# A two-layer graph network on one core: first layer by three exact products, statistics and row sums moved

## What was changed

- From the second graph on, Z is three fp32r products on split operands. The centered tiles are split into three pieces (ScalarE makes the first, VectorE the other two) during C4 of the graph before, the weights once, during C1 of the first graph. Each tile's cross product goes to a bank of its own (Zx), which ScalarE scales into cross_sb; VectorE joins both in one operation of 512 columns, where before ScalarE and VectorE evicted 256 columns each.
- The sums and the squares of the next graph's x are taken by ScalarE between the evictions of C2 instead of by VectorE.
- The weight row sums are taken from H instead of the adjacency slot, six between the tiles of C1 and two behind; a slot is free after its mask. The masks that were taken in A move to Z.
- W1 tiles 0 and 1 both stand ahead of the last C2 quarter.
- Two subtractions on VectorE become scalar_tensor_tensor operations.

```diff
-C4_MASKS = (0, 2, 4, 5)
-Z_MASKS = (1, 3, 5)
-A_MASKS = (1,)
-X_STATS = (2, 5, 8, 8)
+C4_MASKS = (0, 2, 4, 6)
+Z_MASKS = (1, 3, 5, 7)
+C1_SUMS = 6
...
+            def step_z(b, i):
+                take_bank(b, "Zx", i)
+                if i % 2 == 0:
+                    pe.wait_ge(cD_ready, pair(b - 1, i // 2))
+                for f in range(FT):
+                    last = nc.tensor.matmul(acc("Zx", i)[:, :], pieces[2][f][:, i, :], w0_sb[:, 2, f, :],
+                                            start=(f == 0), stop=(f == FT - 1))
+                last.then_inc(acc_full, 1)
+                take_bank(b, "Z", i)
+                for h in range(2):
+                    for f in range(FT):
+                        last = nc.tensor.matmul(acc("Z", i)[:, :], pieces[h][f][:, i, :], w0_sb[:, h, f, :],
+                                                start=(h == 0 and f == 0), stop=(h == 1 and f == FT - 1))
+                last.then_inc(acc_full, 1)
...
                 step_w1(b, 0, first)
+                step_w1(b, 1, False)
                 step_c2(b, C2_LAST)
...
+            def make_z_low(b, i):                       # ScalarE
+                nc.scalar.activation(cross_sb[:, i % 2, :], acc("Zx", i)[:, :], ACT.Copy,
+                                     scale=z_cross[:, i:i + 1]).then_inc(z_low_ready, 1)
+            def sum_x(b, i):
+                nc.scalar.activation(y_sb[:, i % 2, :], x_sb[:, i, :], ACT.Copy, scale=-1.0 / (16 * F),
+                                     accum_out=x_nm[:, i:i + 1]).then_inc(x_summed, 1)
+            def square_x(b, i):
+                nc.scalar.activation(y_sb[:, i % 2, :], x_sb[:, i, :], ACT.Square, scale=1.0 / 16, bias=x_nm[:, i:i + 1],
+                                     accum_out=x_var[:, i:i + 1]).then_inc(x_squared, 1)
...
-                for n in range(C2_LAST):
+                if more:
+                    for i in range(5):
+                        sum_x(b + 1, i)
+                make_u_hi(b, 0)
+                if more:
+                    for i in range(5, NT):
+                        sum_x(b + 1, i)
+                    for i in range(3):
+                        square_x(b + 1, i)
+                make_u_hi(b, 1)
+                if more:
+                    for i in range(3, NT):
+                        square_x(b + 1, i)
+                for n in range(2, C2_LAST):
                     make_u_hi(b, n)
...
             def mask_rows(b, i):                        # VectorE
                 nc.vector.tensor_scalar(H[:, i, :], adj_in[:, i % SLOTS, :], 0.0, None, ALU.not_equal).then_inc(H_set, 1)
+            def sum_d(b, i):
+                nc.vector.scalar_tensor_tensor(out=d_scrap, in0=H[:, i, :].bitcast(F32), scalar=1.0, in1=wrow[:, :],
+                                               op0=ALU.mult, op1=ALU.mult, accum_out=d_sum[:, i:i + 1]).then_inc(d_summed, 1)
+            def split_c(b, q):
+                nc.vector.scalar_tensor_tensor(out=rest, in0=raw, scalar=0.0, in1=top, op0=ALU.max,
+                                               op1=ALU.subtract).then_inc(cL_ready, 1)
+                nc.vector.scalar_tensor_tensor(out=cT[2][:, 2 * q:2 * q + 2, :], in0=rest.bitcast(F32), scalar=-HALF,
+                                               in1=top, op0=ALU.mult, op1=ALU.add).then_inc(cD_ready, 1)
...
                     invert_count(b, e)
                     if e >= 1:
                         make_g_lo(b, "C1", e - 1)
-                    if e == NT // 2:
-                        invert_d(b)
+                    if e < C1_SUMS:
+                        if first and e == 0:
+                            split_w0()
+                            dve.wait_ge(w0_ready, 2)
+                        sum_d(b, e)
                 make_g_lo(b, "C1", NT - 1)
+                for i in range(C1_SUMS, NT):
+                    sum_d(b, i)
+                invert_d(b)
```

More of the change, by code:

```diff
@@ L51, in acc_order @@
     parts = [(c, f) for c in range(chunks) for f in range(FT)]
-    order = [("Z", i) for i in range(NT)] + [("A", i) for i in range(NT)] + [("C1", i) for i in range(NT)]
+    order = [(key, i) for i in range(NT) for key in ("Zx", "Z")] + [("A", i) for i in range(NT)] + [("C1", i) for i in range(NT)]
     order += [("C2", n) for n in range(len(parts) - 1)]
@@ L94, in build @@
     assert PAIRS % TP_BANKS == 0 and 4 * F <= 1024 and NT % SLOTS == 0 and D == 512
-    assert len(C4_MASKS + Z_MASKS + A_MASKS) == NT
+    assert len(C4_MASKS + Z_MASKS) == NT and F == 256
     with ExitStack() as ctx:
@@ L113, in build @@
         s_sb = sb("s_sb", [P, NT, F])
-        zb = sb("zb", [P, NT, F + 1])
+        cT_raw = sb("cT_raw", [P, NT, FT, P])
+        PIECE = F + 2
         tiles_at = nc.sbuf_base
[L117 to L123, removed]
+        tiles_sb = sb("tiles_sb", [P, NT, 3 * PIECE], F32R)
+        plain_sb = shared("plain_sb", [P, NT, 3 * PIECE], F32, tiles_at)
+        pieces = [[tiles_sb[:, :, h * PIECE + f * P:h * PIECE + (f + 1) * P] for f in range(FT)] for h in range(3)]
+        cT = [tiles_sb[:, :, h * PIECE:h * PIECE + F] for h in range(3)]
+        v_lo = tiles_sb[:, :, 0:F]
+        v_hi = tiles_sb[:, :, 2 * PIECE:2 * PIECE + F]
+        v_hi1 = tiles_sb[:, :, 2 * PIECE:2 * PIECE + F + 2]
+        v_ones = tiles_sb[:, :, 2 * PIECE + F:2 * PIECE + F + 2]
+        zab = plain_sb[:, :, 0:2 * PIECE].rearrange("p i (h s) -> p i h s", h=2)
         za = plain_sb[:, :, 0:F]
-        c0 = plain_sb[:, :, 2 * F:3 * F]
+        zb1 = plain_sb[:, :, PIECE:PIECE + F + 1]
+        z_ones = plain_sb[:, :, PIECE + F:PIECE + F + 1]
+        c0 = plain_sb[:, :, 0:F]
         g_sb = sb("g_sb", [P, NT, 2, F], F32R)
-        w0_sb = sb("w0_sb", [P, FT, 2 * F])
+        w0_sb = sb("w0_sb", [P, 3, FT, 2 * F], F32R)
         w1_sb = sb("w1_sb", [P, 3, FT, D], F32R)
@@ L143, in build @@
         beta_cols = shared("beta_cols", [P, DT, P], F32, cross_at)
+        t_at = nc.sbuf_base
         t_sb = sb("t_sb", [P, 2, D])
+        d_scrap = t_sb[:, :, :].rearrange("p j d -> p (j d)")
+        w0_raw = shared("w0_raw", [P, FT, 2 * F], F32, t_at)
         y_sb = sb("y_sb", [P, 2, F])
@@ L155, in build @@
         x_mean = sb("x_mean", [P, NT])
+        x_nm = sb("x_nm", [P, NT])
+        x_var = sb("x_var", [P, NT])
+        minus16 = sb("minus16", [P, NT])
+        c_main = sb("c_main", [P, NT])
+        c_cross = sb("c_cross", [P, NT])
+        z_main = sb("z_main", [P, NT])
+        z_cross = sb("z_cross", [P, NT])
         x1_st = sb("x1_st", [P, NT, 6])
@@ L218, in build @@
         d_ready = sem("d_ready")
-        za_ready = sem("za_ready")
+        z_low_ready = sem("z_low_ready")
+        z_scaled = sem("z_scaled")
+        cH_ready = sem("cH_ready")
+        cL_ready = sem("cL_ready")
+        cD_ready = sem("cD_ready")
+        x_summed = sem("x_summed")
+        x_squared = sem("x_squared")
+        w0H_ready = sem("w0H_ready")
+        w0_rest = sem("w0_rest")
+        w0_ready = sem("w0_ready")
         deg_guarded = sem("deg_guarded")
@@ L322, in _ @@
                 if i < len(C4_MASKS):
-                    sp.wait_ge(adj_used, tile(0, i))
+                    sp.wait_ge(H_set, tile(0, i))
                     load_adj(0, SLOTS + i)
@@ L338, in graph @@
                     for i in range(SLOTS):
-                        sp.wait_ge(adj_used, tile(b, NT - SLOTS + i))
+                        sp.wait_ge(H_set, tile(b, NT - SLOTS + i))
                         load_adj(b + 1, i)
-                    load_wrow(b + 1)
                     for i in range(SLOTS):
@@ L351, in graph @@
                     sp.wait_ge(mean_stored, b * DMA + DMA)
+                    sp.wait_ge(w1_ready, 2)
                     sp.dma_start(mean_row[:, :, :], means.rearrange("(o n) i -> o n i", o=1).to_broadcast([P, P, NT])
                                  ).then_inc(mean_loaded, DMA)
+                    sp.wait_ge(d_summed, tile(b, NT - 1))
+                    load_wrow(b + 1)
                 for i in range(NT):
@@ L358, in graph @@
                         done = C4_MASKS.index(i - 1)
-                        sp.wait_ge(adj_used, tile(b + 1, done))
+                        sp.wait_ge(H_set, tile(b + 1, done))
                         load_adj(b + 1, SLOTS + done)
@@ L424, in sum_weights, with step_z_plain @@
                 last.then_inc(sums_full, 1)
+            def step_z_plain(i):
+                take_bank(0, "Zx", i)
+                take_bank(0, "Z", i)
+                if i % 2 == 0:
+                    pe.wait_ge(cT_ready, i // 2 + 1)
+                for f in range(FT):
+                    last = nc.tensor.matmul(acc("Z", i)[:, :], cT_raw[:, i, f, :], w0_raw[:, f, :],
+                                            start=(f == 0), stop=(f == FT - 1))
+                last.then_inc(acc_full, 2)
+            def step_z(b, i):
+                take_bank(b, "Zx", i)
+                if i % 2 == 0:
+                    pe.wait_ge(cD_ready, pair(b - 1, i // 2))
+                for f in range(FT):
```

(125 more changed lines are left out.)

79 lines of the change are left out of this document (45 added, 34 removed).

## The computation

```python
# for each of 8 graphs; x: 1024 x 256, adj: 1024 x 1024
h   = relu(layernorm(x))
agg = adj @ h / max(adj.sum(-1), 1e-6)
x   = x + relu(concat([h, agg]) @ W.T)              # first layer, W: 256 x 512

h   = relu(layernorm(x))
H   = (adj != 0);  w = adj[0]                       # first row = hyperedge weights
D   = 1 / (H @ w);  B = 1 / H.sum(0)
conv(v, W, b) = D * (H @ (B * (H.T @ (v @ W.T)))) + b
t   = layernorm(relu(conv(h, W1, b1))) * gamma + beta    # W1: 512 x 256
x   = x + (conv(t, W2, b2) + h)                     # W2: 256 x 512
```

## Baseline

| what | value |
|---|---|
| median of three executions | 1079.26 us |
| profiled execution, its own time | 1080.88 us |
| profiled execution, span | 1079.1 us |
| TensorE matmul busy | 1058.0 us (98%) |
| VectorE busy | 709.8 us (66%) |
| GpSimd busy | 375.6 us (35%) |
| ScalarE busy | 297.6 us (28%) |
| granted TensorE clock | 1.00 |

### Profiler output for the unedited kernel

One profiled execution on the slowest core, in us unless ns is written; L12 is line 12 of the kernel. 1 busy time (PEld: TensorE's weight loads), 2 busy tenths in 40 slices (PEclk: granted clock), 3 DMA queues, 4 the chain that ended last, 5 costly groups with the idle time before them and its releaser, 6 DMA issues.

```text
span 1079.1 us, 18372 instructions
## 1 busy us (share of the span) xinstructions
PE 1058.0 (98%) x6048; PEld 902.0 (84%) x6048; DVE 709.8 (66%) x1673; ACT 297.6 (28%) x590; POOL 375.6 (35%) x673
## 2 busy tenths in 40 slices
PE   7999999999999999999999999999999999999999
PEld 4897978979788796887968879698896988969788
DVE  7877477673786737867368574686746866568552
ACT  3233312233122321224212242122421323223231
POOL 4622406334072330823308132081421804118030
PEclk9999999999999999999999999999999999999999
DMA  9540034400354003530036300362013710221001
GB/s 331 210 169 20 1 118 154 179 21 1 117 191 140 20 0 117 217 113 19 5 112 236 107 7 16 108 246 97 0 41 95 266 64 0 67 73 57 1 1 39
DMA packets 47983, 101.83 MB, mean 94 GB/s; under 512 B 5200, under 2 KB 29008, under 8 KB 47952
## 3 DMA queue, kind: packets, MB, share of 16 engines
q1 hardware_dynamic: 47952, 101.43, 27.3%
HBM read 93.00 MB, written 8.42 MB: 94 GB/s over the span
## 4 chain that ended last, share of the span: by engine, by line
PE 93%; DVE 4%; ACT 1%; issue 1%; DMA 0%; DVEq 0%; SPq 0%; ACTq 0%
PE acc L493 20%; PE acc L392 17%; PE acc L393 16%; PE acc L483 10%; PE acc L472 10%; PE acc L436 6%; PE acc L434 6%; PE acc L454 4%; PE tp L463 2%; PE acc L448 2%; DVE t_sb L843 1%; DVE cross_sb L838 1%; DVE tiles_sb L940 1%; DVE tiles_sb L829 1%; ACT t_sb L588 0%
## 5 line engine op out<-in xcount | busy, mean ns | idle before, releaser
L392 PE MATMUL acc<-tiles_sb,H 128*128 128x256 f32 (+1 forms) x1024 | 250.5, 286 | 1.1 <-DVE tiles_sb L940 1.1
L393 PE MATMUL acc<-tiles_sb,H 128*128 128x256 f32 x1024 | 245.7, 281 | 0.0
L493 PE MATMUL acc<-zb,adjT_in 128*128 128x257 f32 x1024 | 224.3, 380 | 1.1 <-DVE zb L872 1.1
L493 PEld LDWEIGHTS acc<-zb,adjT_in 128*128 128x128 f32 x1024 | 193.9, 189 | 33.6 <-issue 3.8
L392 PEld LDWEIGHTS acc<-tiles_sb,H 128*128 128x128 f32 x1024 | 193.6, 189 | 2.9 <-DVE tiles_sb L940 1.5
L393 PEld LDWEIGHTS acc<-tiles_sb,H 128*128 128x128 f32 x1024 | 193.4, 189 | 0.4
L666 POOL TENSOR_TENSOR neg_mean<-zero,x_mv 128x1 f32<-128x1 f32 x64 | 24.0, 376 | 328.2 <-DVE x_mv L895 328.2
L472 PE MATMUL acc<-w_sb,hnT 128*128 128x256 f32 x512 | 122.4, 382 | 0.8
L392 PE MATMUL acc<-g_sb,HT 128*128 128x256 f32 x512 | 119.9, 280 | 0.0
L393 PE MATMUL acc<-g_sb,HT 128*128 128x256 f32 x512 | 119.9, 279 | 0.0
L483 PE MATMUL acc<-w_sb,zb 128*128 128x512 f32 x256 | 111.5, 593 | 0.0
(11 more groups left out here) (83 smaller groups left out, 1474.0 us busy)
## 6 DMA issues: line engine op xcount, KB each, us to landing
adj_in<-in_adj SPq DMA_DIRECT2D x64, 512.0 KB, 5.0
adjT_in<-in_adj_t SPq DMA_DIRECT2D x64, 512.0 KB, 3.4
x_sb<-in_x SPq DMA_DIRECT2D x32, 256.0 KB, 7.7
out<-s_sb SPq DMA_DIRECT2D x64, 128.0 KB, 2.9
zb<-in_x_t SPq DMA_DIRECT2D x7, 1024.0 KB, 7.8
wrow<-in_adj SPq DMA_DIRECT2D x8, 512.0 KB, 8.2
mean_row<-means SPq DMA_DIRECT2D x7, 512.0 KB, 3.5
w_raw<-in_w SPq DMA_DIRECT2D x2, 512.0 KB, 7.7
```

The lines of the kernel that those rows point to most:

```text
L392: nc.tensor.matmul(acc(key, t)[:, 0:wide], lhs, hi, start=(k == 0), stop=False)
L393: last = nc.tensor.matmul(acc(key, t)[:, 0:F], lhs, lo, start=False, stop=(k == NT - 1))
L493: last = nc.tensor.matmul(acc("A", i)[:, 0:F + 1], adjT_in[:, i % SLOTS, k, :], zb[:, k, :], start=(k == 0), stop=(k == NT - 1))
```

## Measured

Change in run time: +0.34%.

The changed kernel takes 1082.52 us (median of 20 runs, 1079.44 to 1087.95), the kernel before beside it 1079.55 us (20 runs, 1078.77 to 1080.67). The ratio is 1.0034, with a 95% interval of 1.0023 to 1.0045: a little slower, where 1074 us was forecast. The profiled execution took 1086.89 us, one of the longest of the 20, with a span of 1084.9 us at a mean granted clock of 0.991.

What follows compares the result with a forecast made beforehand. The prediction took TensorE, busy for 98% of the span, to bound every stage. It summed -19 (first layer), -6 (t_sb wait) and +20.5 us (row sums, weight split) to about -5 us: 1074 us, range 1063 to 1086.

Steps and rivals of the forecast that it cites:

- The step that failed: Every stage: TensorE bounds it, busy for 98% of the span, so the sum is of its work and waits.
- The saving by the fp32r first layer: Z from the second graph on: 48 fp32r products take 11.2 us instead of 13.9, saving 19 us in seven graphs.
- The wait of C2 for VectorE's remainders of C1: C1 into C2: six row sums delay VectorE's last remainder, so TensorE waits some 2.2 us in each graph.
- The first graph, with the split of the new weights: First graph, C1 to C2: the weight split there too costs perhaps 3 us more; all losses 20 to 21 us.
- The two early tiles of W1: W1 stage: a C2 quarter covers two activations, so the 9.6 us t_sb wait mostly goes; 6 us counted.
- The strongest way to slower: C2: ScalarE's statistics delay evictions, W1 starts 1 to 2 us late in seven graphs; near 1086 us; slower overall 0.26.

## Review

### Why the prediction was wrong

**The main cause.** The change makes the kernel slower because the loops over the graphs, on TensorE and on VectorE, no longer stay loaded from pass to pass. TensorE loads its loop again at each of five jumps back, 64 instruction packets of 16 KB in all instead of 18; in the profiled execution it idles 13.7 us there, and the granted clock falls behind four of the five idles. Against the same kernel with both loops moved to where they stay loaded, that execution loses 14.5 us from C4 (the last stage of a graph) to the next Z (the first), and 7.7 us in the Z behind it. It loses 1.6 us more in one C2, at a granted clock of 0.88; the kernel with both loops moved has one such C2 too, so this is not counted to the loads. Moving the two loops by idle instructions (waits on a semaphore that has long been met), with no other change, gives 1063.97 us, a ratio to the kernel before of 0.985 (0.984 to 0.987); as it was made, the change has 1.0034. The loads so cost 1.8%, about 19 us. With TensorE's loop alone moved the kernel took 1072.54 us, a ratio of 0.993 (0.992 to 0.995): VectorE's loading, hidden before behind TensorE's, then shows. And moving the loop of the unchanged kernel, in the same way, slows that by 2.1% (1.7 to 2.5%).

**The step that failed.** The prediction took TensorE to bound every stage and summed its work and its waits on data; it took for granted, as a term of nothing, that the instructions are there. That term measured about 19 us. Nothing in the profile before said that the instructions would come late, but the diff did: with three fp32r products Z has 48 products in the records of one graph where it had 32, each with a weight load, so TensorE's loop grows (6160 products in the whole profile for 6048). The page's instruction queue was the other half: 18 packets for a first graph, a loop of six passes and a last graph means that the loop was loaded once. A pass that is loaded again costs (64 - 19) / 5 = 9 packets. Length alone does not decide: the shorter loop of the kernel before stopped staying loaded when it was moved by 80 instructions, and the longer one stayed when it was moved by 136 or 145. Whether the change lost it by the loop's length or by where the loop starts was not separated. The forecast was 1074 us; that the 1082.52 us measured lies inside its range of 1063 to 1086 us is luck, since a saving three times as large as forecast (16 us instead of 5) met a cost that the sum did not have.

The Trainium skill, "Runtime: NRT & Kernel Launch", section "Instruction fetch mechanics", says that TensorE holds 128 KiB of instructions, filled in blocks of 16 KiB, and that a taken branch to a page outside the two-page window then held stalls until that page is fetched. The traces agree on TensorE's blocks (64 packets, 1.05 MB) and on the stall (up to 3.1 us of idle in the changed kernel). The section also says that prefetch is purely sequential, with no instruction cache that gains from locality; here the measurement decides otherwise, since the loop of the kernel before ran five more passes without a single packet.

**The terms of the sum, one by one.** A table of the fourth graph in the profiled executions, by the starts of each stage's first product in TensorE's timeline, in us (A is the aggregation, C1 and C2 the two products of the first convolution, C3 and C4 those of the last):

| stage | before | change | change, both loops moved |
|---|---|---|---|
| Z | 13.73 | 12.77 | 11.14 |
| A | 27.65 | 27.54 | 27.54 |
| C1 | 15.74 | 15.44 | 15.44 |
| C2 up to W1 | 11.20 | 13.30 | 13.30 |
| W1, last C2 quarter, W2 | 32.19 | 30.52 | 30.55 |
| C3 | 17.03 | 17.25 | 17.25 |
| C4 up to the next Z | 14.94 | 17.10 | 14.54 |
| graph | 132.48 | 133.92 | 129.76 |

- The saving by the fp32r first layer was forecast as 2.7 us a graph, from the spacing of two evictions. It is 2.6 us where nothing disturbs it: right.
- The wait of C2 for VectorE's remainders of C1, because six row sums stand between the count inversions, was forecast as 2.2 us a graph; the stage is 2.1 us longer. With three sums between them that shrinks by 1.2 us a graph. Right, and the largest loss that the change makes by its work. The first graph, with the split of the new weights, was put at 3 us more; there C1 and C2 are 4.7 us longer than before in the changed kernel and 5.6 us with both loops moved, where 5.2 us (2.2 + 3) were counted: about right.
- The two early tiles of W1 were forecast to give 6 us in all: the 9.6 us wait for t_sb (the activations ahead of the transposes, 1.2 us a graph at most), less a part because ScalarE and VectorE would arrive later. The stage is 1.6 to 1.7 us shorter in each graph, 13.5 us in all: mis-sized. The wait for t_sb went entirely, and no wait of W1 took its place; what else got shorter there was not taken apart.
- The strongest way to slower was named as ScalarE's statistics delaying W1. The changed kernel shows no wait of W1: wrong. The time did end between the forecast and the price of that rival, 1086 us, by another cause.
- Without the code loads the change gives about 16 us, 1063.97 us against 1079.81 us beside it, where the sum said 5. Some 7.5 us of the difference are the W1 stage (13.5 for 6), the rest mostly small gains of 0.1 to 0.4 us a graph in A, C1 and C4, whose causes were not tried.

### What to carry to other kernels

Before a loop body on any engine gets longer, or anything ahead of it does, compare the instruction queues' packets on the page: if a loop of several passes shows no more packets than its code has blocks, it lives off what it holds, and it may be one block from losing that. An idle for "issue" right behind a jump back, once a pass, with more packets than before, is this; it costs the load, and here also a lower granted clock behind most of the idles. Idle instructions placed where the engine has room tell whether a kernel suffers from it, and may mend it; how many it takes is to be tried, since here 136 and 145 did it for TensorE and 40 did not.

### What the runs showed of the hardware

- A TensorE loop that costs 9 packets of 16 KB a pass when it is loaded again costs none when it lies better: the same code with 145 more instructions ahead of it has 19 packets in all, with 40 more it has 64. For VectorE the packets are of 8 KB, (38 - 13) / 5 = 5 a pass, and 12 instructions decide (38 against 14 packets).
- One late engine hid the other: VectorE's own reload made TensorE wait for nothing while TensorE reloaded at the same moment, and for 5.3 to 5.8 us as soon as it didn't; the five Zs behind the jumps were then 7.4 to 7.9 us longer in all than with VectorE's loop moved too.
- A wait that is already met is not free: ahead of TensorE's first work, 40 instructions of two such waits each let its first weight load begin at 5.25 us, 80 at 9.55 us (in the kernel before) and 145 at 16.54 us. That is (16.54 - 9.55) / 65 = 108 ns for each, and (9.55 - 5.25) / 40 gives the same. The first 5 us are covered by the wait for the first tile (ready at 4.9 to 5.0 us), so 40 of them cost next to nothing at the start.
- The five jumps cost alike from C4 to the next Z (2.5 to 3.3 us each), but the granted clock of the Z behind them was 0.78, 0.87, 1.00, 0.89 and 0.87 in turn; and the time of the 20 runs spreads over 8.5 us with it, from 1079.44 us at a mean clock of 0.997 to 1087.95 us at 0.989; the kernel before, with a clock of 1.00 in its profile, spread over 1.9 us beside it. With the loop moved by 40 instructions only two of the five Zs had a lower clock in the profiled execution, so the idle alone does not settle it.
